# A gated cross-attention block with routed experts: one table of scatter destinations, copied into the rows by GpSimd

## The chip, the cores and the metric

The kernel runs on one core of one Trainium2 chip. The metric is the device time of one execution in microseconds; the figure quoted for a kernel is the median of its runs. The core has five engines that run side by side, each with its own instruction queue: TensorE (PE in the profile), VectorE (DVE), ScalarE (ACT), GpSimd (POOL) and SyncE (SP, which here only issues transfers). They are ordered among each other by semaphores that the kernel writes by hand.

## The reference

The input `x` is 16 sequences of 128 tokens with 256 features: 2048 tokens. Two sublayers with gates follow each other:

```python
x = x + tanh(g_xattn) * xattn(layernorm(x), ctx, mask, Wq, Wkv)   # 16 heads of 16
x = x + tanh(g_ffn)   * ffn(layernorm(x), w_router, fc1, fc2, gate_w, up_w, down_w)
```

`ffn` is a mixture of 8 experts plus one shared expert. A router of 8 logits picks the best two experts of each token, and a softmax over the two logits weighs them. Each expert is `silu(h @ fc1_proj) * (h @ fc1_gate) @ fc2`, and the shared expert has the same form. Thus 4096 (token, expert) pairs have to be sorted by expert, computed, and brought back to their tokens.

## The kernel before

**Two halves.** In the first half, up to about 200 us of the span, the attention runs over 8 groups (`G`) of two blocks of 128 tokens. In the second, the 39 expert tiles of 128 rows (`NT`) are computed, and then the rest of the shared expert. Between them the sorted rows lie in a DRAM tensor `dispatched` (`xs` in the code).

**The software pipeline of the first half.** Every engine has one loop over steps `s` from 2 to `G + 5`. In a step it does a part of the work for up to six groups at once, in an order written out by hand: at step `s` the DVE takes the maxima of group `s-2` (`maxima`, L855, four per group), normalises the attention output and adds the residual for `s-3` (`attended`, `residual`), makes the normed rows of `s-4` (`norm2`, L895) and its router's choice (`logits`, `choice`), and for `s-5` the slots (`places`, slot numbers written at L935) and the router's weights (`weights`, L938 to L952). An engine does its list strictly in order: an instruction whose semaphores are late holds all behind it.

**The scatter.** Each group's 256 tokens give 512 rows, in four sets of 128 (two token blocks, two choices). A row has 258 words: 256 normed features, in column `D` (256) the row's destination, a number that says to which token and choice the result belongs, and in column `D + 1` its weight. The rows lie in `row_s`, which has two buffers, one for even and one for odd groups. GpSimd's `dispatch(g)` (L481) waits for the slots (`slots_ok`), the weights (`w_ok`) and the copies of the features that ACT makes (`dup_ok`), and issues four indirect DMAs (L487) that scatter 128 rows each into `dispatched`. Each adds 16 to `scat[g % 2]` when it has landed. `norm2`, `places` and `weights` of group `g + 2` wait on that semaphore before they write the same buffer again.

**Where the destinations come from.** At the start GpSimd fills `dest_i` (128 x 4 integers, L466) with the destinations of group 0, and the DVE makes floats of them, `dest_f` (L975). In `weights(g)`, behind the two weight instructions (L946, L947), the DVE copies the four columns of `dest_f` into column `D` of the row buffer (L950), waits for that, takes 4 from each of them, which gives the next group's (L951), and adds 1 to `w_ok`; it then waits for `w_ok` itself. In the DVE's step `weights(s - 5)` stands between `rest` of the queries (L849) and the last of the four maxima, `maxima(s - 2, 1, 1)`.

**GpSimd's list in a step:** `power2(s-3, 0)` (L478, one power of 128 x 1), `dispatch(s-5)`, `power2(s-3, 1)`, then the third bfloat16 piece of the keys and of the queries (`third`, L495, 128 x 512), each of which SP then copies into the stacked operands. The next step's `power2` follows the queries' piece.

**What else the prediction touches:** `pieces` (L863 to L867) splits the maxima in three bfloat16 pieces; PE transposes them (`max_t`, L1282), ACT copies that out, and SP brings it into the stacks for `scores_t` (L1299). `scores` (L1266) makes the score banks that `maxima` reads; its first call in a step waits for the stacked keys and queries. L1383 is the first product of the shared expert, which runs from about 163 us on.

Of the kernel before, what the change touches and what calls it, by code (L numbers as in the profile page):

```python
# [7 lines left out]
ALU = mybir.AluOpType  # L8
# [4 lines left out]
I32 = mybir.dt.int32  # L13
# [4 lines left out]
P = 128  # L18
# [35 lines left out]
def build_program(nc, x, ctx_t, mask, gates, wq, wk, wv, w_router, fc1, fc2, gate_w, up_w, down_w, out):  # L54
    T, D = x.shape
    B = T // P
    G = B // 2
# [19 lines left out]
    with ExitStack() as es:  # L77
        start = {}

        def sb(name, shape, dt=F32):  # L80
            start[name] = (nc.sbuf_base + 31) // 32 * 32
            return es.enter_context(nc.sbuf_tensor(name, shape, dt))
# [5 lines left out]
        def sem(name):  # L88
            return es.enter_context(nc.semaphore(name))


        row_s = sb("row_s", [P, 2, 4, ROW])
# [73 lines left out]
        e_i = sb("e_i", [P, 8], I32)  # L166
        e_f = sb("e_f", [P, 8])
        er_f = sb("er_f", [P, 8])
        dest_i = sb("dest_i", [P, 4], I32)
        dest_f = sb("dest_f", [P, 4])  # L170

        t_i = sb("t_i", [1, NT], I32)
        t_f = sb("t_f", [1, NT])
# [72 lines left out]
            pv_done00 pv_done01 pv_done10 pv_done11 ot_ok0 ot_ok1 ot_done0 ot_done1 o_read0 o_read1  # L246
            ln2_var0 ln2_var1 rs2_ok0 rs2_ok1 xn2_ok0 xn2_ok1 dup_ok0 dup_ok1
            x2t_done xt_ok router_done lg_read dif_ok ex_ok oh_ok w_ok pos_done pos_read slots_ok cum_ok
            scat0 scat1 table_ok pad_out dve_link pool_link
            gu0_done hid0_ok gu_done sil_ok hid_ok down_done base_ok  # L250
            tile_in0 tile_in1 tile_in2 tile_in3 xst_done xst_ok h_done silm_ok act_ok actt_done actt_ok y_done y_ok
            dst_ok ysc0 ysc1 ysc2 ysc3 y_in0 y_in1 y_added sig_ok out_done
# [1 line left out]
        S = {n: sem(n) for n in names}  # L254
# [4 lines left out]
        def two(name):  # L259
            return [S[f"{name}{j}"] for j in range(2)]  # L260
# [11 lines left out]
        ctx_in, qst, kst, rows_in, scat = two("ctx_in"), two("qst"), two("kst"), two("rows_in"), two("scat")  # L272
# [5 lines left out]
        x2t_done, xt_ok, router_done, lg_read = S["x2t_done"], S["xt_ok"], S["router_done"], S["lg_read"]  # L278
        dif_ok, ex_ok, oh_ok, w_ok = S["dif_ok"], S["ex_ok"], S["oh_ok"], S["w_ok"]
        pos_done, pos_read, slots_ok, cum_ok = S["pos_done"], S["pos_read"], S["slots_ok"], S["cum_ok"]  # L280
        table_ok, pad_out = S["table_ok"], S["pad_out"]
        dve_link, pool_link = S["dve_link"], S["pool_link"]
        gu_done, sil_ok, hid_ok, down_done, base_ok = (S["gu_done"], S["sil_ok"], S["hid_ok"], S["down_done"],
# [162 lines left out]
        def _(pool):  # L446
# [8 lines left out]
                                    base=0, pattern=[[-1, P]], channel_multiplier=1).then_inc(const_ok, 1)  # L455
            nc.gpsimd.affine_select(out=ident_b[:, :], in_=ident_b[:, :], compare_op=ALU.not_equal, fill=1.0,
                                    base=0, pattern=[[-1, P]], channel_multiplier=1).then_inc(const_ok, 1)
            nc.gpsimd.affine_select(out=before[:, :], in_=before[:, :], compare_op=ALU.is_gt, fill=0.0,
                                    base=0, pattern=[[1, P]], channel_multiplier=-1).then_inc(const_ok, 1)

            nc.gpsimd.affine_select(out=tri_f[:, :, :], in_=tri_f[:, :, :], compare_op=ALU.is_ge, fill=0.0,
                                    base=0, pattern=[[1, 8], [-1, 8]], channel_multiplier=0).then_inc(const_ok, 1)
            nc.gpsimd.iota(e_i[:, :], pattern=[[1, 8]], base=0, channel_multiplier=0).then_inc(const_ok, 1)
            nc.gpsimd.iota(t_i[:, :], pattern=[[1, NT]], base=0, channel_multiplier=0).then_inc(const_ok, 1)

            nc.gpsimd.iota(dest_i[:, :], pattern=[[-2, 2], [-1, 2]], base=2 * T,  # L466
                           channel_multiplier=-2 * B).then_inc(const_ok, 1)
            nc.gpsimd.memset(zrow[:, :], 0.0).then_inc(zero_row_ok, 1)

# [9 lines left out]
                                        ALU.pow).then_inc(rs2_ok[j], 1)  # L479

            def dispatch(g):  # L481
                pool.wait_ge(slots_ok, g + 1)
                pool.wait_ge(w_ok, g + 1)
                pool.wait_ge(dup_ok[0], g + 1)
                pool.wait_ge(dup_ok[1], g + 1)
                for m in range(4):
                    nc.gpsimd.indirect_dma_start(  # L487
                        xs, bass.IndirectOffsetOnAxis(slot_u[:, g % 2, m:m + 1], 0), row_s[:, g % 2, m, :], None,
                        bounds_check=NULL_ROW + P - 1, oob_is_err=False).then_inc(scat[g % 2], 16)
# [17 lines left out]
            for s in range(2, STEPS):  # L507
                if live(s - 3):
                    power2(s - 3, 0)
                if live(s - 5):  # L510
                    dispatch(s - 5)
                if live(s - 3):
                    power2(s - 3, 1)
                if live(s):
                    third(s, kst, k_rest, k_ok[1], k_pc, k_ok[2])
                    third(s, qst, q_rest, q_ok[1], q_pc, q_ok[2])
# [283 lines left out]
        def _(ve):  # L800
            links = [0]

            def link(ins):

                links[0] += 1
                ins.then_inc(dve_link, 1)
                ve.wait_ge(dve_link, links[0])
# [130 lines left out]
            def weights(g):  # L938

                ve.wait_ge(ex_ok, g + 1)  # L940
                link(nc.vector.tensor_scalar(den[:, :, :], ex[:, :, :], 1.0, None, ALU.add))
                link(nc.vector.reciprocal(sc1[:, :, :], den[:, :, :]))
                if g >= 1:
                    ve.wait_ge(scat[g % 2], 64 * (g // 2) + 16 * (g % 2))
                rows = row_s[:, g % 2, :, :].rearrange("p (j k) c -> p j k c", j=2)
                link(nc.vector.tensor_scalar(rows[:, :, 0, D + 1:D + 2], sc1[:, :, :], tg[:, 1:2], None, ALU.mult))  # L946
                nc.vector.tensor_tensor(rows[:, :, 1, D + 1:D + 2], rows[:, :, 0, D + 1:D + 2], ex[:, :, :],  # L947
                                        ALU.mult).then_inc(dve_link, 1)
                links[0] += 1
                link(nc.vector.tensor_copy(row_s[:, g % 2, :, D], dest_f[:, :]))  # L950
                nc.vector.tensor_scalar(dest_f[:, :], dest_f[:, :], -4.0, None, ALU.add).then_inc(w_ok, 1)  # L951
                ve.wait_ge(w_ok, g + 1)  # L952

            link(nc.vector.memset(v_s[:, :, :, :], 0.0))
            ones = v_s[:, :, :, :].rearrange("p a j (h e) -> p (a j h) e", e=VW)[:, :, HD:HD + 1]
# [16 lines left out]
            nc.vector.tensor_copy(e_f[:, :], e_i[:, :]).then_inc(dve_link, 1)  # L972
            nc.vector.tensor_copy(t_f[:, :], t_i[:, :]).then_inc(dve_link, 1)
            links[0] += 2
            link(nc.vector.tensor_copy(dest_f[:, :], dest_i[:, :]))  # L975
            link(nc.vector.tensor_scalar(er_f[:, :], e_f[:, :], float(R), None, ALU.mult))
            relink()
            for s in range(2, STEPS):
# [21 lines left out]
                if live(s - 5):  # L1000
                    weights(s - 5)
# [648 lines left out]
```

## Time and profile before

| | us |
|---|---|
| median of three runs | 374.57 (374.55 to 376.88) |
| the profiled execution | 373.2 |
| its span, first to last instruction | 371.3 |
| PE busy | 316.7 (85%) |
| DVE busy | 258.9 (70%) |
| ACT busy | 170.8 (46%) |
| POOL busy | 120.7 (33%) |

The profile is of one execution, whose time is 1.9 us more than its span. A busy share is a mean over the whole span; which engine sets the time in a stretch is read from the chain of waits and from the timeline of the stretch. A timeline row gives the start, the duration, the engine, the line, the operation, output and input, and, in brackets, how long the engine was idle before and what ended that.

### The profile page before, as it was taken

Reading aid. Unit: us, or ns where it says so; the run is one execution under the profiler, and the core shown is the slowest. Engines: PE = TensorE matmul, PEld = TensorE weight load, DVE = VectorE, ACT = ScalarE, POOL = GpSimd, SP = SyncE. Lnnn points to the kernel's source line nnn. Section 1 sums busy time; section 2 is a strip of 40 time slices with the busy share of each in tenths; the row PEclk is TensorE's granted clock in tenths of the full one; section 3 lists DMA queues with packets and bytes.
Section 4 is the critical chain, followed back from the end, with each engine's and each line's share of the span. In section 5 each row is a group of like instructions: output and inputs, shape, how many; then the busy total and the mean of one; then the engine's idle time right before and its main releaser. Section 6 shows DMA issues by size and latency. Waiting matters only on the chain.

```text
span 371.3 us, 7928 instructions
## 1 busy us (share of the span) xinstructions
PE 316.7 (85%) x2404; PEld 256.7 (69%) x2405; DVE 258.9 (70%) x777; ACT 170.8 (46%) x325; POOL 120.7 (33%) x131
## 2 busy tenths in 40 slices
PE   1967889897976978697979958999898999999994
PEld 1856768786765857553437546889787887888884
DVE  5366769799988697946628996666565765644786
ACT  2436666766663554443455502544343443434131
POOL 4541131143526132432440170554333343332000
PEclk9989999999999696988989996999999999999998
DMA  8775556465659274101120410333233232310683
GB/s 226 223 214 140 164 141 205 150 192 171 188 181 290 90 218 156 54 30 43 43 72 0 130 44 15 85 95 105 82 100 94 73 100 74 95 39 12 237 320 113
DMA packets 34912, 46.44 MB, mean 125 GB/s; under 512 B 5599, under 2 KB 29539, under 8 KB 34370
## 3 DMA queue, kind: packets, MB, share of 16 engines
q1 hardware_dynamic: 28002, 28.77, 27.0%
q10 hardware_dynamic: 3424, 8.72, 7.2%
q0 software_dynamic: 3456, 8.56, 6.6%
q8 instruction: 17, 0.28, 0.3%
q14 instruction: 13, 0.11, 0.1%
HBM read 21.55 MB, written 12.62 MB: 92 GB/s over the span
## 4 chain that ended last, share of the span: by engine, by line
PE 49%; DVE 19%; SPq 9%; DMA 8%; issue 7%; ACT 5%; POOL 2%; ACTq 1%; DVEq 0%; POOLq 0%
PE ps L1504 28%; SPq L346 4%; PE ps L1383 4%; DVE mx L855 4%; SPq L353 3%; DMA stacks<-work 3%; DVE fc_lo L1078 3%; DVE fc_lo L1072 2%; PE ps L1554 2%; PE ps L1299 2%; PE ps L1470 2%; PE ps L1266 2%; DMA stacks<-mx_t 2%; PE ps L1249 2%; PE ps L1215 1%
## 5 line engine op out<-in xcount | busy, mean ns | idle before, releaser
L527 POOL DMA_INDIRECT expert_rows<-v_s,slot_u x39 | 38.3, 981 | 76.5 <-ACT v_s L768 61.4
L855 DVE TENSOR_REDUCE mx<-ps 128x8 f32<-128x1024 f32 x32 | 39.1, 1223 | 14.8 <-PE ps L1266 14.1
L495 POOL TENSOR_TENSOR work<-work 128x512 bf16<-128x512 f32 x16 | 18.5, 1157 | 68.1 <-ACT work L578 68.1
L1504 PE MATMUL ps<-fc_hi,xs_hi 128*128 x78 | 35.2, 451 | 6.2 <-DVE xs_lo L1100 6.2
L609 ACT ACTIVATE probs<-ps 128x1024 f32<-128x1024 f32 x32 | 32.6, 1020 | 15.9 <-PE ps L1299 11.9
L1119 DVE TENSOR_TENSOR probs<-ps,probs 128x256 f32<-128x256 f32 x39 | 16.6, 425 | 32.8 <-ACT probs L761 27.8
L487 POOL DMA_INDIRECT dispatched<-row_s,slot_u x32 | 31.7, 989 | 21.4 <-DVE dest_f L951 12.4
L761 ACT ACTIVATE probs<-ps 128x256 f32<-128x256 f32 x39 | 15.0, 385 | 49.4 <-PE ps L1504 49.2
L1504 PE MATMUL ps<-fc_lo,xs_hi 128*128 x78 | 31.6, 405 | 0.0
L1504 PE MATMUL ps<-fc_hi,xs_lo 128*128 x78 | 31.5, 404 | 0.0
L1266 PE MATMUL ps<-stacks 96*128 96x128 bf16 x256 | 21.1, 229 | 9.0 <-DVE mx L855 4.0
L768 ACT ACTIVATE v_s<-ps,wt 128x256 f32<-128x256 f32 x39 | 18.5, 475 | 18.9 <-PE ps L1504 9.9
L1299 PE MATMUL ps<-stacks 99*128 99x128 bf16 x256 | 21.0, 228 | 6.6 <-DMA stacks<-mx_t 3.8
L1266 PEld LDWEIGHTS ps<-stacks 96*128 96x128 bf16 x256 | 16.7, 103 | 13.5 <-DVE mx L855 6.3
L1299 PEld LDWEIGHTS ps<-stacks 99*128 99x128 bf16 x256 | 16.8, 102 | 11.3 <-DMA stacks<-mx_t 4.5
L1128 DVE CAST act_hi<-ps 128x256 fp32r<-128x256 f32 x39 | 16.5, 423 | 8.7 <-PE ps L1554 8.7
L1315 PE MATMUL ps<-probs,v_s 128*32 128x128 f32 x512 | 20.2, 294 | 2.6 <-ACT probs L609 2.1
L1504 PE MATMUL ps<-fc_hi,act_hi 128*128 x78 | 22.0, 282 | 0.1
L1504 PE MATMUL ps<-fc_hi,act_lo 128*128 x78 | 22.1, 283 | 0.0
L1504 PE MATMUL ps<-fc_lo,act_hi 128*128 x78 | 22.0, 283 | 0.0
L1504 PEld LDWEIGHTS ps<-fc_hi,xs_hi 128*128 128x128 f32 x78 | 15.2, 195 | 9.2 <-issue 6.6
L1249 PE MATMUL ps<-wv_s,ctx_s 96*128 96x256 f32 x64 | 19.3, 454 | 0.7 <-ACT work L584 0.7
(195 smaller groups left out, 810.7 us busy)
## 6 DMA issues: line engine op xcount, KB each, us to landing
stacks<-work SPq DMA_DIRECT2D x93, 128.0 KB, 2.4
probs<-dispatched SPq DMA_DIRECT2D x39, 129.0 KB
fc_s<-in_fc ACTq DMA_DIRECT2D x8, 512.0 KB, 3.5
stacks<-expert_rows SPq DMA_DIRECT2D x4, 1024.0 KB, 6.0
fc_s<-in_fc ACTq DMA_DIRECT2D x8, 256.0 KB, 4.1
ctx_s<-in_ctx_t SPq DMA_DIRECT2D x8, 192.0 KB, 3.1
x_all<-in_x SPq DMA_DIRECT2D x1, 1536.0 KB, 8.4
out<-x_all SPq DMA_DIRECT2D x3, 512.0 KB, 6.6
```

What stands on the lines that cost most here:

```text
L487: nc.gpsimd.indirect_dma_start(xs, bass.IndirectOffsetOnAxis(slot_u[:, g % 2, m:m + 1], 0), row_s[:, g % 2, m, :], None, bounds_check=NULL ...
L495: nc.gpsimd.tensor_tensor(out[:, 2, :], rest, out[:, 1, :], ALU.subtract).then_inc(ready, 1)
L527: nc.gpsimd.indirect_dma_start(ys, bass.IndirectOffsetOnAxis(dst_u[:, r:r + 1], 0), y_out[:, r, :], None, bounds_check=2 * T - 1, oob_is_e ...
L609: nc.scalar.activation(probs[:, 2 * j + h], ps_t, ACT.Exp, scale=HD ** -0.5).then_inc(probs_ok[j][h], 1)
L768: nc.scalar.activation(y_out[:, r, :], ps[:, 5 + r % 2, 0:D], ACT.Copy, scale=wt[:, r:r + 1]).then_inc(y_ok, 1)
L855: nc.vector.reduce_max(mx[:, j, 8 * h:8 * h + 8], ps_s, AX_X).then_inc(max_ok[j][h], 1)
L1119: nc.vector.tensor_tensor(act[:, par], ps[:, 2 + par, FI:2 * FI], sil[:, par], ALU.mult).then_inc(act_ok, 1)
L1249: last = nc.tensor.matmul(ps_v[:, D * j:D * j + D], ctx_s[:, g % 2, k, P * j:P * j + P], wv_s[:, k, :], start=k == 0, stop=k == 1)
L1266: last = nc.tensor.matmul(ps_s[:, n, :], q_st[at], k_st[at], start=True, stop=True)
L1299: last = nc.tensor.matmul(ps_t[:, n, :], k_st[at], q_st[at], start=True, stop=True)
L1315: last = nc.tensor.matmul(ps_o[row:row + VW, blk:blk + P], v_s[:, g % 2, j, VW * head:VW * head + VW], probs[:, 2 * j + h, n, :], start=Tr ...
L1504: ins = nc.tensor.matmul(out, a, b, start=first and n == 0, stop=last and n == 2)
```

## The change

All destinations are made once. `dest_i` and `dest_f` become 128 x 8 x 4, filled by one iota and one conversion at the start. The DVE's copy (L950) and subtraction (L951) in `weights`, and the wait that follows, are gone; `w_ok` is now raised by the second weight instruction. GpSimd's `dispatch(g)` begins with waits for the buffer (`scat`) and, in group 0, for the table (`dests_ok`), copies the group's four columns into the row buffer, and waits for its own copy (`places_in`), before the waits that it had and the four scatters.

```diff
-            nc.gpsimd.iota(dest_i[:, :], pattern=[[-2, 2], [-1, 2]], base=2 * T,
+            nc.gpsimd.iota(dest_i[:, :, :], pattern=[[-4, G], [-2, 2], [-1, 2]], base=2 * T,
                            channel_multiplier=-2 * B).then_inc(const_ok, 1)
...
             def dispatch(g):
+                if g >= 1:
+                    pool.wait_ge(scat[g % 2], 64 * (g // 2) + 16 * (g % 2))
+                if g == 0:
+                    pool.wait_ge(dests_ok, 1)
+                nc.gpsimd.tensor_copy(row_s[:, g % 2][:, :, D], dest_f[:, g, :]).then_inc(places_in, 1)
+                pool.wait_ge(places_in, g + 1)
                 pool.wait_ge(slots_ok, g + 1)
                 pool.wait_ge(w_ok, g + 1)
...
                 nc.vector.tensor_tensor(rows[:, :, 1, D + 1:D + 2], rows[:, :, 0, D + 1:D + 2], ex[:, :, :],
-                                        ALU.mult).then_inc(dve_link, 1)
-                links[0] += 1
-                link(nc.vector.tensor_copy(row_s[:, g % 2, :, D], dest_f[:, :]))
-                nc.vector.tensor_scalar(dest_f[:, :], dest_f[:, :], -4.0, None, ALU.add).then_inc(w_ok, 1)
-                ve.wait_ge(w_ok, g + 1)
+                                        ALU.mult).then_inc(w_ok, 1)
...
-            link(nc.vector.tensor_copy(dest_f[:, :], dest_i[:, :]))
+            nc.vector.tensor_copy(dest_f[:, :, :], dest_i[:, :, :]).then_inc(dests_ok, 1)
+            ve.wait_ge(dve_link, links[0])
             link(nc.vector.tensor_scalar(er_f[:, :], e_f[:, :], float(R), None, ALU.mult))
```

The two tables also get larger in the declarations (`dest_i`, `dest_f`: `[P, G, 4]`), and two semaphores are added.

## Rows read from the trace of the kernel before

**Rows 1.** The page's chain that ended last, by engine, shares of the span.
```profile
PE 49%; DVE 19%; SPq 9%; DMA 8%; issue 7%; ACT 5%; POOL 2%; ACTq 1%; DVEq 0%; POOLq 0%
```
**Rows 2.** Timeline of the DVE at the weights of groups 3 and 4.
```profile
134.91 0.16 DVE L947 TENSOR_TENSOR row_s<-row_s,ex 128x2 f32<-128x2 f32 x1
134.98 0.17 DVE L950 COPY row_s<-dest_f 128x4 f32<-128x4 f32 x1
135.18 1.07 DVE L951 TENSOR_SCALAR dest_f<-dest_f 128x4 f32<-128x4 f32 x1
136.29 1.22 DVE L855 TENSOR_REDUCE mx<-ps 128x8 f32<-128x1024 f32 x1
...
151.51 0.16 DVE L947 TENSOR_TENSOR row_s<-row_s,ex 128x2 f32<-128x2 f32 x1
151.79 0.17 DVE L951 TENSOR_SCALAR dest_f<-dest_f 128x4 f32<-128x4 f32 x1
151.99 1.23 DVE L855 TENSOR_REDUCE mx<-ps 128x8 f32<-128x1024 f32 x1
```
**Rows 3.** Groups by line, engine and shape: count, busy us, mean ns, idle before.
```profile
L951 DVE TENSOR_SCALAR dest_f<-dest_f 128x4 f32<-128x4 f32 x8 | 5.0, 622 | 0.3
```
**Rows 4.** Timeline of POOL at the scatters of groups 0, 3 and 4.
```profile
84.27 0.97 POOL L487 DMA_INDIRECT dispatched<-row_s,slot_u  x1 [0.30 <-issue]
...
135.07 1.16 POOL L495 TENSOR_TENSOR work<-work 128x512 bf16<-128x512 f32 x1 [7.34 <-ACT work L578]
136.19 0.54 POOL L478 TENSOR_TENSOR rs<-ve,mhalf 128x1 f32<-128x1 f32 x1
137.11 1.04 POOL L487 DMA_INDIRECT dispatched<-row_s,slot_u  x1 [0.39 <-issue]
...
141.03 0.97 POOL L487 DMA_INDIRECT dispatched<-row_s,slot_u  x1 [0.30 <-issue]
...
152.82 1.04 POOL L487 DMA_INDIRECT dispatched<-row_s,slot_u  x1 [2.41 <-DVE dest_f L951]
```
**Rows 5.** Who waited for whom, DVE, 75 to 195 us: total, times, longest.
```profile
DVE mx L855 <- PE ps L1266: 5.2, 4, 2.8
DVE row_s L895 <- DMA dispatched<-row_s,slot_u: 0.3, 1, 0.3
```
**Rows 6.** Timeline of PE around the weights of groups 3 and 4.
```profile
138.46 0.24 PE L1282 MATMUL ps<-ident_b,mx_pc 128*48 128x128 bf16 x1 [1.41 <-issue]
...
141.07 1.04 PE L1266 MATMUL ps<-stacks 96*128 96x128 bf16 x8 [0.48 <-DMA stacks<-work]
...
154.17 0.24 PE L1282 MATMUL ps<-ident_b,mx_pc 128*48 128x128 bf16 x1 [0.74 <-DVE mx_pc L867]
```
**Rows 7.** Groups by line and shape on POOL: two small operations.
```profile
L478 POOL TENSOR_TENSOR rs<-ve,mhalf 128x1 f32<-128x1 f32 x16 | 8.8, 549 | 26.6 <-DVE ve L888 25.1 <-issue 1.2
L466 POOL IOTA dest_i<- 128x4 int32 x1 | 0.1, 122 | 0.0
```
**Rows 8.** Timeline of the DVE where `norm2` follows a scatter.
```profile
89.00 0.72 DVE L895 TENSOR_SCALAR row_s<-x_all,mv,rs 128x256 f32<-128x256 f32 x2
...
145.39 0.73 DVE L895 TENSOR_SCALAR row_s<-x_all,mv,rs 128x256 f32<-128x256 f32 x2 [0.29 <-DMA dispatched<-row_s,slot_u]
```
**Rows 9.** Transfers from 142.4 to 145.0 us: rate in 40 slices, then two queues.
```profile
GB/s 0 252 318 381 191 445 381 191 0 0 0 0 0 0 0 0 0 0 0 0 0 0 0 0 0 64 0 0 0 0 0 0 64 0 0 0 0 0 0 0
q0 software_dynamic: 48, 0.13, 15.1%
q8 instruction: 1, 0.02, 3.9%
```
**Rows 10.** Timeline of the DVE where the start-up conversions end.
```profile
25.09 1.22 DVE L855 TENSOR_REDUCE mx<-ps 128x8 f32<-128x1024 f32 x1 [0.20 <-DVE er_f L976]
```
**Rows 11.** Busy us (and instructions) in two stretches: PE, PEld, DVE, ACT, POOL; then PEclk, DMA, GB/s.
```profile
161.00:167.00 6.00, 5.46 (x52) 3.09 (x51) 2.71 (x12) 2.91 (x7) 2.35 (x3) 1.00 0.07 24
171.30:174.50 3.20, 3.20 (x8) 1.48 (x7) 2.95 (x12) 0.00 (x0) 0.56 (x1) 0.50 0.00 0
```

More of the change, by code:

```diff
@@ L168, in build_program @@
         er_f = sb("er_f", [P, 8])
-        dest_i = sb("dest_i", [P, 4], I32)
-        dest_f = sb("dest_f", [P, 4])
+        dest_i = sb("dest_i", [P, G, 4], I32)
+        dest_f = sb("dest_f", [P, G, 4])
         t_i = sb("t_i", [1, NT], I32)
@@ L248, in build_program @@
             x2t_done xt_ok router_done lg_read dif_ok ex_ok oh_ok w_ok pos_done pos_read slots_ok cum_ok
-            scat0 scat1 table_ok pad_out dve_link pool_link
+            scat0 scat1 dests_ok places_in table_ok pad_out dve_link pool_link
             gu0_done hid0_ok gu_done sil_ok hid_ok down_done base_ok
@@ L280, in build_program @@
         pos_done, pos_read, slots_ok, cum_ok = S["pos_done"], S["pos_read"], S["slots_ok"], S["cum_ok"]
+        dests_ok, places_in = S["dests_ok"], S["places_in"]
         table_ok, pad_out = S["table_ok"], S["pad_out"]
```

## The prediction, made before the changed kernel was run

> **What bounds the kernel now.** I read the page's chain of waits first, to see whether the engines that the change touches set the end. They do so only in part: PE makes 49% of the chain, the DVE 19%, POOL 2% [rows 1]. So what the change takes from the DVE counts only where the chain passes through the DVE just behind the weights, and what it gives to POOL only where somebody waits for a scatter. I therefore went to the timelines of the DVE and POOL around each of the eight `weights` and `dispatch`, and then looked for the next place at which each engine waits for another.
>
> The DVE's timeline shows that the removed work is dearer than its size. L951, on 128 x 4 numbers, takes 0.17 us in group 4 but 1.07 us in group 3 [rows 2]; its mean over the eight groups is 622 ns [rows 3]. It is four of about 1.07 (groups 0 to 3) and four of 0.17 (groups 4 to 7): (4 x 1.07 + 4 x 0.17) / 8 = 0.62, which is that mean. In group 3 it ends at 135.18 + 1.07 = 136.25, and POOL's query piece L495 ends at 135.07 + 1.16 = 136.23 [rows 4]. So the DVE is held until POOL's long instruction is done. The Trainium skill (Advanced Engine Details and Errata, Mode Summary) says that GpSimd's instructions and the DVE's two-port modes block each other, and these two ends, 0.02 us apart, agree.
>
> **Part 1: two DVE instructions and a wait leave.** In group 3 the next instruction, the last maximum L855, starts at 136.29; without the two it can follow L947 directly, at 134.91 + 0.08 = 134.99, where 0.08 is my estimate of the overlap with which small neighbours start (L950 starts 0.07 behind L947). That is 1.30 us earlier, and the same holds in groups 0 to 2. In group 4 it is 151.99 - 151.59 = 0.40 [rows 2]. In groups 5 to 7 there are no maxima left, and the DVE waits for the shared expert afterwards, so I count nothing there.
>
> What of it reaches the end? In groups 0 to 3 the DVE soon stands still anyway: the first maximum of the next step waits for PE's scores in all four, 5.2 us in total and 2.8 at most [rows 5]. Those scores (L1266) wait in group 3 for a transfer into the stacks, at 141.07 [rows 6], which hangs on nothing that `weights` does: the queries' piece is finished before the scatters. PE's transposition of the pieces (L1282, 138.46) would come up to 1.30 earlier, but PE then waits for that same transfer. So the DVE's 4 x 1.30 us turn into idle time: 0. In group 4 the DVE works without a pause to the end of the pieces, and PE waits 0.74 us for them (L1282 at 154.17 [rows 6]). Here the saving counts, except that the scores for that maximum end a little before it; I take 0.3 of the 0.40, with ends 0 and 0.40.
>
> **Part 2: POOL's copy and its two waits.** The trace has no such copy on POOL. From the two sides: the iota on 128 x 4 takes 122 ns, the power on 128 x 1 takes 549 ns [rows 7]. I take 0.12, since the iota has the copy's size and no costly arithmetic, and keep 0.55 as the other end. [...]
>
> The wait for the own copy costs more than the copy. In group 4 POOL had been idle, `w_ok` came with the end of L951 at 151.96, and the first scatter began at 152.82: 0.86 later. In group 3 it is 137.11 - 136.25 = 0.86 too, although POOL's power ran until 136.19 + 0.54 = 136.73 in the meantime, so its sequencer prepares a scatter while the engine still works [rows 2, 4]. With the change that preparation can't start before the copy's semaphore, and the copy stands behind the power: 136.73 + 0.12 + 0.86 = 137.71. The scatters of group 3 start 0.60 later than now, and so in groups 0 to 2, where POOL's order is the same. The ends: 0.12 if the preparation goes on beside the copy, 1.03 with a copy of 0.55. In groups 4 to 7 POOL waits for the DVE, so the copy is done long before, and `w_ok` comes with L947 (151.67) in place of L951 (151.96): 0.29 earlier. The added waits for `scat` and for the table hold nothing: the DVE's `norm2` of the same group has passed the same value of `scat` a step earlier. Behind the scatters in POOL's queue stand `power2(s-3, 1)` and the next two pieces; the pieces wait for ACT (7.34 us of idle time before the query piece of group 3 [rows 4]), which swallows 0.60.
>
> Who waits for the scatters? `norm2` of the group two later, and it has waited once, 0.29 us, behind group 3 (until 145.39) [rows 5, 8]. In group 0 the last scatter is issued at 84.27 and `norm2` comes at 89.00, 4.73 us later without a wait [rows 4, 8]. For group 3 the last issue is at 141.03, 4.36 before the wait's end, and I don't think that the issue sets that end: from 142.4 on, nearly all of the last set goes through in eight slices of 0.065 us, and then two short bursts follow at about 144.0 and 144.5, while one instruction fetch holds 3.9% of 16 engines for 2.6 us, which is one engine for 1.6 us [rows 9]. I read this as a few rows queued behind the fetch on its engine. If so, a scatter issued 0.60 later meets the same end, the usual landing is well under 4.36, and nothing is lost. If not, `norm2` moves by 0.60 behind group 3, and by 4.36 + 0.60 - 4.73 = 0.23 behind group 0. Without such a fetch in its way the wait of 0.29 goes. I take 0, with ends -0.29 and +0.83.
>
> **Part 3: the start.** The iota and the conversion grow from 4 to 32 columns, and one wait between conversions is shortened. The first maximum waits 0.20 us for the last of these [rows 10]; I take -0.05, ends -0.15 and +0.1 (half the wait). The iota lies far ahead of its reader.
>
> **Sum.** -0.3 - 0 - 0.05, about -0.4 us. The profiled execution would come to 373.2 - 0.4 = 372.8; its span lies 1.9 below its time. The median of the runs is 1.4 above the profiled execution, and I move it by the same amount: 374.57 - 0.4 = 374.2. With the ends of the parts (-0.40 - 0.29 - 0.15, and 0 + 0.83 + 0.1) this case reaches from 373.7 to 375.5.
>
> **The rivals.**
>
> (a) Slower, through the scatters: the copy's self-wait makes the row buffer late. Its place is `norm2` (L895), its price is the scatters' delay less the slack. With a delay of 1.03 and a landing 4.36 us behind the issue everywhere, group 0 would lose 4.36 + 1.03 - 4.73 = 0.66 and group 3 1.03; for groups 1 and 2 I put nothing. That is 1.69 less the 0.35 of parts 1 and 3: 375.9. It decides from a delay of 0.37 on in group 0 (4.73 - 4.36), and from zero in group 3. For it speaks that group 3 waits already; against it that none of the others does [rows 5]. [...]
>
> (b) Faster: the DVE sets the pace of the whole attention after all. Then 4 x 1.30 + 4 x 0.40 = 6.8 us go, 367.8. Against it stand the four idle stretches before the maxima [rows 5]: an engine that waits for PE in each step doesn't set the pace.
>
> (c) A stretch at another clock. Where PE has pauses the granted clock has fallen: it is 0.50 from 171.3 to 174.5 and 1.00 from 161 to 167 [rows 11], that is 1.2 and 2.4 GHz. A change of a few tenths of a microsecond in PE's pauses can add or remove such a stretch; with PE busy throughout one of 3.2 us costs 3.2 / 2 = 1.6 us, two of them 3.2. To either side: 372.6 or 375.8, at most 371 or 377.4 with two.
>
> **How the numbers follow.** My case 0.61, (a) 0.17, (b) 0.09, (c) 0.13. The range of 371.4 to 376.6 holds my case, (a) and one stretch of (c); (b), two stretches of (c) and the far end of (a) are left out, together about 0.17. A measurement of this kernel tells about 1%, 3.7 us, from no change. Faster by over 1% (below 370.8) is (b) and a little of (c): 0.11. Slower by over 1% (above 378.3) needs (a) and (c) together, or a price that I have not seen: 0.06. Within 1%: 0.83.
>
> **What would show it.** Right: on the DVE, L947 is followed at once by L855, in groups 0 to 3 about 1.3 us earlier behind L849 than now, and the idle time before the next step's first maximum grows by about as much; on POOL, a copy of 0.1 to 0.2 us behind `power2`, and the first scatter about 0.9 behind its end; the waits of `norm2` for scatters stay below 1 us in total. Wrong: idle time of `norm2` behind several scatters (rival a), a pace per step in the attention that is shorter by more than 0.5 us (rival b), another pattern of clock in the slices (rival c), or a copy of over 0.6 us.

## The result and the profile after

The changed kernel is a little slower: 376.87 us (median of 22 runs, 373.86 to 380.28) against 374.63 us for the kernel before (22 runs, 372.37 to 379.14), a ratio of 1.0047 with a 95% interval of 1.0024 to 1.007. Measured again later, beside another kernel, it was 376.42 against 374.14 us, 1.0086 [1.005, 1.0122]. The ratios count only runs in the faster of two states, the medians all runs, so the two differ a little. By either it is a loss of some 2 to 3 us where a gain of 0.4 was forecast; it is under 1%.

The profiled execution took 376.4 us (span 374.5) against 373.2 (span 371.3). Part of these 3.2 us is the clock: in this execution PE ran at half clock (1.2 in place of 2.4 GHz) for one stretch of 3.4 us more than in that of before, and such stretches move from one execution to the next. So I compare steps that hold no such stretch, and come back to the clock at the end. A step is the time from one group's first maximum on the DVE to the next group's. "The step of group 0" is the one in which the rows of group 0 are scattered; it begins with the first maximum of group 3 and ends with that of group 4. Its two ends, first before and then after:

```profile
69.35 1.22 DVE L855 TENSOR_REDUCE mx<-ps 128x8 f32<-128x1024 f32 x1 [1.46 <-PE ps L1266]
86.30 1.23 DVE L855 TENSOR_REDUCE mx<-ps 128x8 f32<-128x1024 f32 x1 [0.48 <-PE ps L1266]
```

```profile
70.35 1.23 DVE L862 TENSOR_REDUCE mx<-ps 128x8 f32<-128x1024 f32 x1 [1.65 <-PE ps L1270]
87.94 1.23 DVE L862 TENSOR_REDUCE mx<-ps 128x8 f32<-128x1024 f32 x1 [2.81 <-remote]
```

It took 16.95 us and takes 17.59.

The chain of the page, for [rows 1]: PE has lost 3 points, the DVE and "issue" have won, and a releaser that the profile can't name appears.

```profile
PE 46%; DVE 22%; issue 9%; SPq 7%; DMA 6%; ACT 4%; POOL 2%; another core or an unknown queue 1%; ACTq 1%; DVEq 0%; POOLq 0%
```

The DVE's timeline at the weights of groups 3 and 4, for [rows 2]:

```profile
138.54 0.16 DVE L954 TENSOR_TENSOR row_s<-row_s,ex 128x2 f32<-128x2 f32 x1
138.62 1.22 DVE L862 TENSOR_REDUCE mx<-ps 128x8 f32<-128x1024 f32 x1
...
153.24 1.22 DVE L862 TENSOR_REDUCE mx<-ps 128x8 f32<-128x1024 f32 x1
...
155.04 0.16 DVE L954 TENSOR_TENSOR row_s<-row_s,ex 128x2 f32<-128x2 f32 x1
155.18 1.23 DVE L862 TENSOR_REDUCE mx<-ps 128x8 f32<-128x1024 f32 x1
```

The last maximum (L855 before, L862 now) follows the weights 0.08 us behind the start of L954; the add that lasted until POOL's long instruction was done is gone. The half of the change on the DVE does what it says.

POOL's timeline at the scatters of groups 0 and 3, for [rows 4]:

```profile
79.17 1.15 POOL L502 TENSOR_TENSOR work<-work 128x512 bf16<-128x512 f32 x1 [7.51 <-DVE row_s L954]
80.29 0.54 POOL L479 TENSOR_TENSOR rs<-ve,mhalf 128x1 f32<-128x1 f32 x1
80.77 0.19 POOL L487 COPY row_s<-dest_f 128x4 f32<-128x4 f32 x1
81.87 1.10 POOL L494 DMA_INDIRECT dispatched<-row_s,slot_u  x1 [0.91 <-POOL row_s L487]
...
85.83 0.98 POOL L494 DMA_INDIRECT dispatched<-row_s,slot_u  x1 [0.30 <-issue]
...
138.71 1.15 POOL L502 TENSOR_TENSOR work<-work 128x512 bf16<-128x512 f32 x1 [7.96 <-DVE row_s L954]
...
140.30 0.19 POOL L487 COPY row_s<-dest_f 128x4 f32<-128x4 f32 x1
141.30 1.06 POOL L494 DMA_INDIRECT dispatched<-row_s,slot_u  x1 [0.81 <-POOL row_s L487]
...
145.22 0.98 POOL L494 DMA_INDIRECT dispatched<-row_s,slot_u  x1 [0.30 <-issue]
```

Between the end of the copy and the first scatter lie 0.81 to 0.91 us in which the profile shows no work on POOL. In group 3 the first scatter starts 2.59 us behind the query's piece (141.30 - 138.71), where it was 137.11 - 135.07 = 2.04: 0.55 later.

Now to who waits. The DVE's waits between 75 and 195 us, for [rows 5], and `norm2` where it waits, for [rows 8]:

```profile
DVE mx L862 <- PE ps L1270: 6.3, 3, 3.9
DVE mx L862 <- remote: 5.6, 2, 2.8
...
DVE row_s L902 <- DMA dispatched<-row_s,slot_u: 1.6, 2, 0.9
```

```profile
148.88 0.74 DVE L902 TENSOR_SCALAR row_s<-x_all,mv,rs 128x256 f32<-128x256 f32 x2 [0.91 <-DMA dispatched<-row_s,slot_u]
162.62 0.74 DVE L902 TENSOR_SCALAR row_s<-x_all,mv,rs 128x256 f32<-128x256 f32 x2 [0.71 <-DMA dispatched<-row_s,slot_u]
```

`norm2` waited 0.3 us once and now waits 1.6 in two places. The entry to look at is the second line, which has no counterpart before: two first maxima of 2.8 us each whose releaser is given as "remote". Besides work of the DVE itself the maxima wait only for PE's scores, and PE had been done with them. The chain of waits over the first of the two (start, length, what) shows the same stretch:

```profile
84.97 0.07 DVE ve L895
85.04 0.05 issue
85.11 2.81 another core or an unknown queue
87.92 0.02 issue
87.94 1.23 DVE mx L862
```

PE and ACT there, first of the changed kernel and then of the kernel before, in the step in which group 0 is scattered (L1303 and L1299 write the scores that ACT's exp, L616 and L609, reads; L1270 and L1266 those of the first maximum):

```profile
84.60 0.62 PE L1303 MATMUL ps<-stacks 99*128 99x128 bf16 x8
85.41 0.62 PE L1270 MATMUL ps<-stacks 96*128 96x128 bf16 x8 [0.18 <-issue]
...
87.85 1.02 ACT L616 ACTIVATE probs<-ps 128x1024 f32<-128x1024 f32 x1 [2.32 <-remote]
```

```profile
83.67 0.61 PE L1299 MATMUL ps<-stacks 99*128 99x128 bf16 x8
85.36 0.62 PE L1266 MATMUL ps<-stacks 96*128 96x128 bf16 x8 [1.08 <-DMA stacks<-work]
...
86.21 1.02 ACT L609 ACTIVATE probs<-ps 128x1024 f32<-128x1024 f32 x1 [1.67 <-remote]
```

The scores of exp end at 84.60 + 0.62 = 85.22 and exp starts at 87.85, 2.63 us later. In the kernel before it is 84.28 and 86.21, 1.93 us. Meanwhile POOL issues scatters: the last starts at 85.83 now and at 84.27 before, so exp starts 2.02 us behind it here and 1.94 there, and the first maximum 2.11 and 2.03. The trace's semaphore events say that it is the signal that comes late (modelled end of PE's work, then when its signal came, us):

| PE's work, step of group 0 | before | after |
|---|---|---|
| values' projection (L1249; L1253) | 83.83, 86.09 | 84.57, 86.35 |
| scores for exp (L1299; L1303) | 84.28, 86.19 | 85.22, 87.82 |
| scores for the first maximum (L1266; L1270) | 85.98, 86.28 | 86.03, 87.92 |

The three signals of before come within 0.2 us, though the work behind them ends 2 us apart; of after, the last two come within 0.1 us. These events are a second witness only, for many are missing in this stretch: from 81 to 86 us the trace of before has 1 to 10 of them per us, where the kernel without these scatters (below) has 19 to 31. What carries the reading is that exp and the maximum themselves start late. PE's ends are modelled, not observed. The Trainium skill (Perfetto Trace Analysis, Tensor Engine Instruction) says so too, and puts the signal behind the acknowledgement of the written bytes; this trace can't show that step, but in the steps ahead of the scatters (20 to 80 us, before) the lag between the two times is at most 0.04 us, so the model isn't the cause.

Signals of ACT weren't late there. The exp ahead of this one ends at 84.54, and PE's scores that wait for it start at 84.60 (in the kernel before 83.55 and 83.67):

```profile
83.54 1.00 ACT L616 ACTIVATE probs<-ps 128x1024 f32<-128x1024 f32 x1
```

From this I formed **theory H**: while POOL issues a group's indirect scatters, signals of PE's finished work reach ACT and the DVE late; the last come free about 2.0 to 2.3 us behind the start of the fourth scatter. So the first maximum of the next step hangs on the scatters' issue, and what the copy and its wait put ahead of the scatters is paid in each step where this is the last to arrive. The rivals: D, the shorter weights on the DVE disturb the step; N, only `norm2` waits for scatters; C, the first maximum waits for the transfer into the stacks.

### The profile page after: what moved, and what is told of

It reads as the page before. It is cut to its first block, busy times and chain, and to the rows that moved or that the text cites. A ratio compares the mean times of both kernels' runs of the same rounds, so it can differ in the third digit from the quotient of the medians.

```text
span 374.5 us, 7917 instructions
## 1 busy us (share of the span) xinstructions
PE 317.2 (85%) x2404; PEld 256.4 (68%) x2405; DVE 252.3 (67%) x761; ACT 170.5 (46%) x325; POOL 122.1 (33%) x139
## 4 chain that ended last, share of the span: by engine, by line
PE 46%; DVE 22%; issue 9%; SPq 7%; DMA 6%; ACT 4%; POOL 2%; another core or an unknown queue 1%; ACTq 1%; DVEq 0%; POOLq 0%
PE ps L1508 29%; DVE mx L862 4%; PE ps L1387 3%; SPq L347 3%; DVE fc_lo L1082 3%; SPq L354 3%; DVE fc_lo L1076 2%; PE ps L1558 2%; DMA stacks<-work 2%; PE ps L1474 2%; PE ps L1319 2%; DMA stacks<-mx_t 2%; PE ps L1303 1%; PE ps L1270 1%
## 5 line engine op out<-in xcount | busy, mean ns | idle before, releaser
L862 DVE TENSOR_REDUCE mx<-ps 128x8 f32<-128x1024 f32 x32 | 39.1, 1223 | 23.1 <-PE ps L1270 16.8
L616 ACT ACTIVATE probs<-ps 128x1024 f32<-128x1024 f32 x32 | 32.6, 1019 | 18.2 <-PE ps L1303 11.7
L1270 PE MATMUL ps<-stacks 96*128 96x128 bf16 x256 | 21.2, 230 | 11.9 <-DVE mx L862 6.5
L1270 PEld LDWEIGHTS ps<-stacks 96*128 96x128 bf16 x256 | 16.8, 104 | 16.9 <-DVE mx L862 8.9
L1303 PE MATMUL ps<-stacks 99*128 99x128 bf16 x256 | 22.8, 239 | 6.5 <-issue 5.9
L1303 PEld LDWEIGHTS ps<-stacks 99*128 99x128 bf16 x256 | 18.0, 107 | 11.9 <-issue 9.7
L1319 PE MATMUL ps<-probs,v_s 128*32 128x128 f32 x512 | 22.0, 306 | 3.4 <-ACT probs L616 1.8
L1319 PEld LDWEIGHTS ps<-probs,v_s 128*32 128x32 f32 x512 | 15.2, 121 | 6.4 <-ACT probs L616 2.8
```

What stands on the lines that cost most here:

```text
L616: nc.scalar.activation(probs[:, 2 * j + h], ps_t, ACT.Exp, scale=HD ** -0.5).then_inc(probs_ok[j][h], 1)
L862: nc.vector.reduce_max(mx[:, j, 8 * h:8 * h + 8], ps_s, AX_X).then_inc(max_ok[j][h], 1)
L1270: last = nc.tensor.matmul(ps_s[:, n, :], q_st[at], k_st[at], start=True, stop=True)
L1303: last = nc.tensor.matmul(ps_t[:, n, :], k_st[at], q_st[at], start=True, stop=True)
L1319: last = nc.tensor.matmul(ps_o[row:row + VW, blk:blk + P], v_s[:, g % 2, j, VW * head:VW * head + VW], probs[:, 2 * j + h, n, :], start=Tr ...
```

## The experiments

**The POOL half alone.** The kernel before, with a copy of four columns that nobody reads, and the wait for it:

```diff
             def dispatch(g):
+                nc.gpsimd.tensor_copy(junk[:, 0:4], mhalf[:, 0:4]).then_inc(places_in, 1)
+                pool.wait_ge(places_in, g + 1)
                 pool.wait_ge(slots_ok, g + 1)
```

> The kernel before, with only GpSimd's half of the change: ahead of each group's scatters GpSimd copies four columns of a constant into a scratch tile and waits for its own copy; the DVE keeps its two instructions. Theory H (PE's completion signals to ACT and the DVE are held while scatters are being issued and come free about 1.1 us behind the end of the fourth, so a later scatter makes each step longer): the first scatter starts 0.5 to 0.6 us later in groups 0 to 3, the steps of groups 0 and 1 grow from 17.8 to 18.3 us, the time rises by 1.5 to 2.5 us, to a ratio of 1.004 to 1.007. Rival N (only norm2, which waits for the landed scatters, loses): the step of group 0 stays at 17.8, and only norm2 behind groups 3 and 4 waits about 0.6 each, ratio 1.002 to 1.004. Rival D (it is the removal on the DVE, with other phases of its instructions against GpSimd's, that costs): no change, ratio 0.999 to 1.001.

377.27 us (before 374.84, median of 35 runs), ratio 1.0061 [1.0026, 1.0096]. POOL and ACT in the step of group 0:

```profile
79.51 0.18 POOL L484 COPY junk<-mhalf 128x4 f32<-128x4 f32 x1
80.60 1.10 POOL L491 DMA_INDIRECT dispatched<-row_s,slot_u  x1 [0.91 <-POOL junk L484]
...
86.74 1.02 ACT L613 ACTIVATE probs<-ps 128x1024 f32<-128x1024 f32 x1 [3.01 <-remote]
```

The step of group 0 takes 17.75 us and that of group 1 18.42 (16.95 and 17.82 before). The whole loss is there without any change on the DVE: rival D falls.

**A longer instruction in its place.** The same with a power on 128 x 4 (1.03 us) for the copy:

```diff
+                nc.gpsimd.tensor_tensor(junk[:, 0:4], junk[:, 4:8], mhalf[:, 0:4], ALU.pow).then_inc(places_in, 1)
+                pool.wait_ge(places_in, g + 2)
```

> The kernel before, with a longer operation of GpSimd ahead of each group's scatters, a power of 128 x 4 into a scratch tile, about 1.0 us, and the wait for it; the DVE keeps its two instructions. Theory H: the first scatter starts about 1.4 us later in groups 0 to 3, the steps of groups 0 and 1 grow by about 1.4 us, to 19.2, and the time by 4 to 6 us, a ratio of 1.011 to 1.016. Rival N: only norm2 waits, the step of group 0 grows by less than 0.5 us, ratio 1.004 to 1.008. Rival D: ratio 0.999 to 1.002.

```profile
82.61 1.08 POOL L492 DMA_INDIRECT dispatched<-row_s,slot_u  x1 [0.90 <-POOL junk L485]
```

377.5 us, ratio 1.0073 [1.003, 1.0115]. The step of group 0 grows from 17.75 us (with the copy) to 18.12 for scatters that start 0.84 later, and the time is that of the copy within its interval. The direction is H's, the size is not: a delay isn't paid in full, and I had forecast a total that assumed so. The time lies in the range of rival N; against N speaks the step, which is 1.17 longer than before where N had it grow by less than 0.5. The first maximum comes 1.74 us behind the start of the fourth scatter here, sooner than the 2.0 to 2.3 of the theory.

**The copy ahead of the power.** The changed kernel; the copy goes ahead of `power2`, its wait stays where it was:

```diff
             for s in range(2, STEPS):
+                if live(s - 5):
+                    place(s - 5)
                 if live(s - 3):
                     power2(s - 3, 0)
                 if live(s - 5):
                     dispatch(s - 5)
```

> The changed kernel, with GpSimd's copy moved ahead of power2(s-3, 0), and the wait for it left at the head of the scatters, so that it is over when the scatters are due; the DVE's two instructions stay out. Theory H: the scatters of groups 0 to 3 start at most 0.1 us later than before the change, in groups 4 to 7 about 0.3 earlier; the steps are back at 17.7 to 17.9 us, and the time lies 0.3 to 1.0 us below the kernel before, ratio 0.997 to 0.999. Rival N: the same, since norm2 gets its rows as early as before. Rival D: the time stays where the change put it, ratio 1.003 to 1.007.

> The changed kernel with the copy moved ahead of the power on POOL, a second time, to tell its time from that of the kernel before and of the DVE half alone. Theory H: the scatters start at most 0.1 us later than in the kernel before, so the time is that of the kernel before within 0.8 us: 374.0 to 375.6. Rival P (the POOL copy costs by being there at all, wherever it stands): 376 to 377.5, as in the changed kernel.

375.24 us (before 374.84), ratio 0.9931 [0.9883, 0.9979], and the second time 375.34 (before 375.64), ratio 1.0035 [0.9992, 1.0077]. The two intervals don't overlap, so the first is not to be leaned on: its lowest run, 369.78, lies 1.3 us under the next, and which runs the ratio counts hangs on the lowest. The second interval holds no change as well as the loss of the changed kernel, 1.0047, so the times alone can't tell this kernel from either. The step of group 0 can: it takes 16.99 and 17.05 us, against 16.95 before and 17.59 after. (The next step, 19.99 and 18.75, holds a half-clock stretch in both.) POOL in the second:

```profile
79.56 0.19 POOL L487 COPY row_s<-dest_f 128x4 f32<-128x4 f32 x1
79.71 0.54 POOL L479 TENSOR_TENSOR rs<-ve,mhalf 128x1 f32<-128x1 f32 x1
80.66 1.10 POOL L496 DMA_INDIRECT dispatched<-row_s,slot_u  x1 [0.40 <-issue]
```

The first scatter comes 80.66 - 79.75 = 0.91 behind the copy's end here too, but 0.54 of it now lies beside the power. By this step it is not the copy that costs but its place: right ahead of the scatters its signal is the last that they wait for.

**Scatters ahead of both powers**, the copy a step earlier, between the pieces:

```diff
             for s in range(2, STEPS):
+                if live(s - 5):
+                    dispatch(s - 5)
                 if live(s - 3):
                     power2(s - 3, 0)
-                if live(s - 5):
-                    dispatch(s - 5)
...
                     third(s, kst, k_rest, k_ok[1], k_pc, k_ok[2])
+                if live(s - 4):
+                    place(s - 4)
```

> The changed kernel, with GpSimd's copy made in the step before, between the third pieces of the keys and of the queries, and the scatters put ahead of both powers: nothing but the third piece of the queries stands ahead of them, and the weights come 1.3 us earlier than before the change. Theory H: the first scatter starts 0.5 to 0.7 us earlier against the third piece than in the kernel before, the steps of groups 0 and 1 shorten by about as much, to 17.1 to 17.4 us, and the time falls by 1.5 to 3 us, ratio 0.992 to 0.996. Rival N: the steps of groups 0 and 1 stay at 17.8, and the gain is below 1 us, ratio 0.997 to 1.000. Rival D: ratio 1.003 to 1.007.

375.78 us, ratio 1.0007 [0.9969, 1.0045]. POOL's first scatter, and PE's scores for the first maximum:

```profile
79.43 1.10 POOL L496 DMA_INDIRECT dispatched<-row_s,slot_u  x1 [0.17 <-issue]
```

```profile
85.50 0.62 PE L1275 MATMUL ps<-stacks 96*128 96x128 bf16 x8 [0.47 <-DMA stacks<-work]
```

The scatters start 0.8 us sooner than before, counted from the query's piece, and the step is 16.89 us, hardly shorter: now PE's scores wait for the transfer into the stacks and end at 86.12, 0.04 ahead of the maximum. The gain that H had forecast, 1.5 to 3 us, isn't there: this is the other bound, and the reason why a delay costs and an advance doesn't gain.

**No scatters in groups 0 and 1** (left out here: the waits that go with it, and the fixed rows of the second half, which the next kernel has too):

```diff
+                if g < 2:
+                    nc.gpsimd.memset(junk[:, 4 * g:4 * g + 4], 0.0).then_inc(places_in, 1)
+                else:
                     for m in range(4):
                         nc.gpsimd.indirect_dma_start(
```

> The kernel before, but groups 0 and 1 issue no scatter at all (a memset of 128x4 stands in for the four), and the second half of the kernel, from the expert tiles on, works on fixed rows; so only the attention is read, up to about 120 us. Theory H (while POOL issues scatters, PE's signals to ACT and the DVE are held, and come free about 2.1 us after the last scatter's start): the waits of ACT's exp that end on a signal and not on PE's work (1.67 and 1.63 us in the steps of groups 0 and 1) fall below 0.2 us, and the first maxima come at the modelled ends of their scores; the steps of these two groups take at most 16.7 and 17.4 us instead of 16.95 and 17.82. Rival C (the first maxima wait for the transfer into the stacks, which the scatters have nothing to do with): the steps stay at 16.9 and 17.8. Rival N (only norm2 waits for scatters): the same 16.9 and 17.8, and the held waits of exp stay.

The step of group 0 takes 16.57 us and that of group 1 16.08 (16.95 and 17.82 before). PE and ACT in group 0's step:

```profile
83.72 0.61 PE L1310 MATMUL ps<-stacks 99*128 99x128 bf16 x8
85.23 0.62 PE L1277 MATMUL ps<-stacks 96*128 96x128 bf16 x8 [0.90 <-DMA stacks<-work]
```

```profile
84.37 1.02 ACT L614 ACTIVATE probs<-ps 128x1024 f32<-128x1024 f32 x1 [0.21 <-PE ps L1310]
```

Exp starts 0.04 us behind the end of its scores, where it was 1.93; the releaser has its name back. Rivals C and N fall as the cause of the late starts: both had 16.9 and 17.8. (At 16.57 the step is bound as C says, by the transfer for which PE waits 0.90 us.) The one execution took 367.9 us, but its second half isn't comparable, so only the steps count.

**Plain transfers in place of the indirect ones, groups 0 and 1.**

```diff
                 for m in range(4):
+                    if g < 2:
+                        nc.gpsimd.dma_start(xs[P * (4 * g + m):P * (4 * g + m) + P, :],
+                                            row_s[:, g % 2, m, :]).then_inc(scat[g % 2], 16)
+                        continue
                     nc.gpsimd.indirect_dma_start(
```

> The kernel before, but groups 0 and 1 write their rows with four plain transfers issued by GpSimd to fixed rows instead of four indirect ones, and the second half of the kernel works on fixed rows; so only the attention is read. Theory H in its narrow form (it is the indirect issue, about 1 us each on POOL, that holds the signals): issues take far less than 1 us each, the signals to ACT and the DVE come with PE's work, and the steps are those of the kernel without scatters, at most 16.7 and 17.4 us. H in its wide form (any transfer that GpSimd issues does it): waits of exp of over 1 us on a signal stay, and the first maxima come about 2 us after the last issue's start. Rival C (the stacks' transfer sets it): the steps stay at 16.9 and 17.8 us.

The step of group 0 takes 17.86 us: longer, not shorter. POOL, PE and ACT in it:

```profile
80.50 2.23 POOL L488 DMA_DIRECT2D dispatched<-row_s  x4
```

```profile
84.14 0.61 PE L1303 MATMUL ps<-stacks 99*128 99x128 bf16 x8
87.14 0.62 PE L1270 MATMUL ps<-stacks 96*128 96x128 bf16 x8 [2.38 <-DMA stacks<-work]
```

```profile
84.80 1.02 ACT L613 ACTIVATE probs<-ps 128x1024 f32<-128x1024 f32 x1 [0.21 <-PE ps L1303]
```

Two things have to be told apart. Exp starts 0.05 us behind its scores, so the late signals belong to the indirect form (H's narrow form holds in this). The bytes are the same: both forms move 192 packets and 0.53 MB on GpSimd's queue. But PE's scores for the first maximum wait 2.38 us for the transfer into the stacks, so this step is bound as rival C says, and my number for it was wrong. That the four transfers, now issued together within 2.23 us, get in the way of that one is likely, and wasn't tested.

**The DVE half alone.** The table of 32 columns stays, the add is gone, and the DVE copies the four itself:

```diff
+                nc.vector.tensor_copy(row_s[:, g % 2, :, D], dest_f[:, g, :]).then_inc(w_ok, 1)
                 nc.vector.tensor_tensor(rows[:, :, 1, D + 1:D + 2], rows[:, :, 0, D + 1:D + 2], ex[:, :, :],
-                                        ALU.mult).then_inc(dve_link, 1)
-                links[0] += 1
-                link(nc.vector.tensor_copy(row_s[:, g % 2, :, D], dest_f[:, :]))
-                nc.vector.tensor_scalar(dest_f[:, :], dest_f[:, :], -4.0, None, ALU.add).then_inc(w_ok, 1)
-                ve.wait_ge(w_ok, g + 1)
+                                        ALU.mult).then_inc(w_ok, 1)
...
-                pool.wait_ge(w_ok, g + 1)
+                pool.wait_ge(w_ok, 2 * (g + 1))
```

> The DVE half alone: the table of 32 columns, and the DVE copies a group's four ahead of its last product; its add of 128x4 is gone, and POOL has no copy. The DVE's add was what POOL's scatters waited for (until 136.25 in group 3), so w_ok now comes about 1.2 us earlier and POOL's power (until 136.73) is what is late next. Theory H: the last scatters of groups 0 to 3 start 0.3 to 0.5 us earlier than before, the first maxima follow them by 2.0 to 2.3 us unless their own scores are later, the steps of groups 0 and 1 take 16.5 to 16.9 and 17.4 to 17.7 us, and the time is 0.5 to 1.5 us below the kernel before, 373.4 to 374.4. Rival N (the first maxima have nothing to do with the scatters): the steps stay at 16.95 and 17.82, and only group 4 gains, 0.3 us: 374.5. Rival D (the DVE's saving itself unsettles the step, as in the changed kernel): slower by 1 to 2 us, 376 or more.

> The DVE half alone a second time, on the same chip as the changed kernel. Theory H: 0.3 to 1.5 us below the kernel before, ratio 0.996 to 0.999, and 2 to 3 us below the changed kernel. Rival N: no difference from the kernel before beyond 0.3 us.

> The changed kernel once more, beside the DVE half alone. Theory H: the steps of groups 0 and 1 at 17.4 to 17.7 and 18.2 to 18.5 us where no half-clock stretch falls into them, exp in them waiting over 2 us on a held signal, and 1.2 to 2.4 us above the kernel before. Against H: steps at 16.95 and 17.82 as before while the time is still above it; then the loss lies later in the kernel.

374.02 us (before 375.64), ratio 0.9975 [0.9937, 1.0013]; the second time 372.6 (before 374.14), 0.9972 [0.9946, 0.9998]. The changed kernel took 376.42 beside the second, with steps of 17.72 and 18.22 us (a half-clock stretch begins 1.1 us before the end of the latter) and exp waiting 2.24 us in the first, as H had it. So the DVE half is about 1.0 us faster than the kernel before (0.0028 x 374), at the edge of what these runs can tell, and 3.8 us faster than the changed kernel. Its steps of group 0 (16.86, 16.78) and group 1 (17.78, 17.56) are 0.04 to 0.26 us shorter than before, too little to tell H from N. The DVE and POOL around the weights of group 3:

```profile
135.98 0.17 DVE L947 COPY row_s<-dest_f 128x4 f32<-128x4 f32 x1
136.06 0.15 DVE L948 TENSOR_TENSOR row_s<-row_s,ex 128x2 f32<-128x2 f32 x1
136.13 1.22 DVE L855 TENSOR_REDUCE mx<-ps 128x8 f32<-128x1024 f32 x1
```

```profile
137.26 0.54 POOL L478 TENSOR_TENSOR rs<-ve,mhalf 128x1 f32<-128x1 f32 x1
137.97 1.03 POOL L487 DMA_INDIRECT dispatched<-row_s,slot_u  x1 [0.17 <-issue]
```

The copy costs the DVE 0.08 us from start to start. The scatter starts 0.17 us behind the power, and 1.82 behind the query's piece, sooner than the 2.04 of before: with `w_ok` early, all of POOL's 0.86 lies beside its own work.

The steps of group 0 of all complete kernels, none with a half-clock stretch in it, against the distance from the start of the query's piece to the first scatter:

| kernel | piece to first scatter, us | step of group 0, us |
|---|---|---|
| scatters ahead of both powers | 1.34 | 16.89 |
| the DVE half alone, twice | 1.83, 1.83 | 16.86, 16.78 |
| before | 2.13 | 16.95 |
| copy ahead of the power, twice | 2.21, 2.21 | 16.99, 17.05 |
| after, twice | 2.70, 2.70 | 17.59, 17.72 |
| the POOL half alone | 2.70 | 17.75 |
| a power in place of the copy | 3.54 | 18.12 |

From about 2.2 us on the step grows with the distance, by 0.5 to 0.8 for the first 0.5; below, it stays near 16.9.

## Why the prediction was wrong

**The step that failed** is the one of part 2 that asks "Who waits for the scatters?" and answers: `norm2` of the group two later. Exp and the first maximum of the next step wait for them too, through PE's late signals. I priced the delay of 0.60 us in groups 0 to 3 at 0 through the slack of `norm2`. It costs 17.59 - 16.95 = 0.64 in the step of group 0 and 18.32 - 17.82 = 0.50 in that of group 1: 1.1 together. The steps of groups 2 and 3 hold half-clock stretches and can't be compared. The rows were there: [rows 5] show the first maxima of before waiting, and I read that wait as one for PE's work, without laying the end of that work beside the end of the wait; at exp the gap was 1.93 us.

**`norm2` itself.** Here rival (a) was right in the place and in part in the price: the wait grew from 0.29 to 1.62 us, by 1.3 in the first profile (in the second it is 0.7 in all, 0.4 more). I had given it to groups 0 and 3; it fell behind groups 3 and 4. My reading of the landing was half right: from the last issue of group 3 (145.22) to the end of the wait (148.88) it is 3.66 us now, against 4.36, so the landing of before was indeed longer than it need be. But `norm2` of this execution came at 148.88 - 0.91 = 147.97, 2.75 behind the issue, where I had counted on at least 4: a slack read in one execution was taken as fixed. Nor does this wait follow the delay: it is 0.8 us in the DVE half alone, where the scatters come sooner than before, and 0.5 with the power in place of the copy. So its share in the loss isn't shown.

**What held.** Part 1: L947's place (now L954) is followed at once by the maximum; in group 4 the distance between the two maxima fell from 151.99 - 149.72 = 2.27 us (149.72 is the start of the one ahead in the trace of before) to 155.18 - 153.24 = 1.94, a gain of 0.33 for a forecast of 0.3; in groups 0 to 3 the saving went into idle time before the maxima, 11.9 us in place of 5.2. Rival (b) falls with it. Part 2's own working: the first scatter 0.81 to 0.91 behind the copy (0.86 forecast), scatters 0.55 to 0.57 later in groups 3 and 0 (0.60 forecast). Only the copy was larger, 0.19 us for 0.12. The Trainium skill (GPSIMD Engine Reference, Elementwise — side-by-side cycle accounting) has it as the rule to use the DVE for elementwise work; that held here, though for the place of the wait and not for the engine's speed (the copy takes 0.19 us on POOL and 0.17 on the DVE). Part 3: the first maximum still waits 0.20 us behind `er_f`, so nothing was gained there that these traces show.

**Rival (c), the clock,** has a larger share than one profile tells, and the sum had no term for it. The mean granted clock of all runs is 0.940 and 0.942 in the two measurements of the changed kernel, and 0.949 in the kernel before beside the second. With levels of 1.2 and 2.4 GHz that is some 44 us of an execution at the lower one, against 38. Among the runs of one kernel, each further us at the lower level goes with 0.2 to 0.4 us of time (0.30 in a common fit to the 198 runs whose clock is on record). So an estimate gives 5.6 x 0.30 = 1.7 of the 2.2 us between the means of that measurement to the clock. It comes with POOL's half (0.937 alone) and not with the DVE's (0.948 and 0.952 alone). Whether the later scatters bring it, by changing PE's pauses, wasn't tested; with the copy ahead of the power, where the step is short again, it is 0.945 and 0.940.

**The sum.** 1.1 at the two steps, 0.4 to 1.3 at `norm2`, less 0.33: 1.2 to 2.1 us, an estimate from the rows without the clock, for a measured 0.0047 x 374 = 1.8 and 3.2 (intervals from 0.9 to 2.6 and from 1.9 to 4.6). With the clock's 1.7 it would be more than was measured by the first, so these parts can't simply be added: how much of the 1.1 reaches the end isn't shown. By halves, from the measured ratios: POOL's +0.0061, the DVE's -0.0028, together +0.0033, or 1.2 us, inside the interval of the first measurement and below that of the second. The median of 376.87 lies 0.27 above the range; that it stays within 1% of before was the likeliest case and came out.

**What is open.** What holds PE's signals isn't shown: the runs tell that it takes the indirect form, and that in the kernel before it ends 0.85 to 1.04 us behind the end of the fourth issue (85.24, from 84.27 + 0.97). The form alone isn't enough: in groups 2 and 5 to 7 no such lag was seen, as in group 2, where scores end at 120.12 and their signal comes 0.01 later, during the fourth scatter (from 119.64). And why a further delay costs less than the first half microsecond wasn't settled.

## What to carry to other kernels

An instruction put right ahead of an issue, with a wait for its own signal, costs more than its duration: it takes away the preparation that ran beside other work (here 0.19 us of copy became 0.55). Put such a copy earlier in the queue, or leave it on an engine whose signal is already there; the DVE half of this change, without the POOL half, was some 1.0 us faster than the kernel before, at the edge of what was told. And before an instruction's delay is priced at zero, lay the end of each producer's work beside the start of its reader: where they lie 2 us apart and the releaser has no name, something else than that producer sets the pace. Last, lay the granted clock of all runs beside their times before rows of one execution are added up to the loss: here most of it may have gone with the clock.

## What the runs showed that was not expected

While GpSimd issued the indirect scatters of groups 0 and 1, signals of PE's finished work came late, by 1.93 and 2.63 us in the two kernels, and in a burst: the signals of three pieces of work that end between 83.83 and 85.98 all came between 86.09 and 86.28. Without scatters the lag was 0.04, with plain transfers from the same engine 0.05. Signals of ACT to PE came within 0.12 us meanwhile. And POOL needed 0.81 to 0.91 us between the last signal that an indirect scatter waits for and its start, whatever the signal came from, but 0.17 behind its own last instruction when that signal was early.
